# An adaLN block in float32: the order of the prologue's loads and of its first normalised rows

## The edit

The loads are dealt out anew over the two queues: SyncE's now issues both first parts of x, the identity, the first pair's query and key weights, the second third of `wmod`, the value weights, the rest of x and the last third of `wmod` with the mask, while ScalarE's issues only c and the first third of `wmod`. The last two thirds of `wmod` have a semaphore each. On DVE the statistics of tiles 0 and 1 now precede the three small operations on c, and the copy of the transposed modulation stands between the first and the second pair of rows. For batches 0 and 1 the transposes go to four separate banks, one for each batch and half of the features; ScalarE scales and shifts the left half, DVE the right one. The second third of the modulation goes to bank 7 and waits for that bank's copy. GpSimd's instructions are the same.

```diff
--- before.py
+++ after.py
@@ -134,7 +134,11 @@
         pT_bank, oT_bank, out_bank = bank[5], bank[6], bank[7]
 
 
-        zT_bank = [[bank[3], bank[4], bank[5], bank[6]], [bank[0]] * B]
+        def zT_bank(layer, b, k):
+
+            if layer == 1:
+                return bank[0][:, k * S:(k + 1) * S]
+            return bank[3 + 2 * b + k][:, 0:S] if b < 2 else bank[3 + b][:, k * S:(k + 1) * S]
         gu_banks = ((bank[1], bank[2]), (bank[3], bank[4]))
 
         down_bank = [(bank[5], 0), (bank[5], D), (bank[6], 0), (bank[6], D),
@@ -145,7 +149,7 @@
 
         x_in = [sem(f"x_in{i}") for i in range(3)]
         ident_in, mask_in, c_in = sem("ident_in"), sem("mask_in"), sem("c_in")
-        wmod_in = [sem(f"wmod_in{i}") for i in range(2)]
+        wmod_in = [sem(f"wmod_in{i}") for i in range(3)]
         wqk_in, wv_in, wo_in, wffn_in = sem("wqk_in"), sem("wv_in"), sem("wo_in"), sem("wffn_in")
         exp_c, silu_ready = sem("exp_c"), sem("silu_ready")
         mod_psum, mod_copied = sem("mod_psum"), sem("mod_copied")
@@ -158,7 +162,7 @@
         x2_ready = sem("x2_ready")
         z_ready = sem("z_ready")
         zT_ready = sem("zT_ready")
-        haff_ready = sem("haff_ready")
+        haff_ready, haff_right = sem("haff_ready"), sem("haff_right")
         hT_hi, hT_ready = sem("hT_hi"), sem("hT_ready")
         zeros, acc_zero = sem("zeros"), sem("acc_zero")
         wqk_split = sem("wqk_split")
@@ -212,12 +216,15 @@
             def load_ffn(pair):
                 sp.dma_start(wffn_raw[:, :], wffn[:, bass.ds(pair * FFN_STEP, FFN_STEP)]).then_inc(wffn_in, 16)
 
-            sp.dma_start(cT_sb[:, :, :], cT).then_inc(c_in, 16)
             load_x(0, slice(0, 2))
             load_x(1, slice(2, 4))
+            sp.dma_start(ident[:, :], identity).then_inc(ident_in, 16)
             load_qk(0)
+            sp.dma_start(wmod_sb[:, :, 2 * D:4 * D], wmod[:, :, 2 * D:4 * D]).then_inc(wmod_in[1], 16)
+            load_v(0)
             load_x(2, slice(4, NT))
-            load_v(0)
+            sp.dma_start(wmod_sb[:, :, 4 * D:6 * D], wmod[:, :, 4 * D:6 * D]).then_inc(wmod_in[2], 16)
+            sp.dma_start(mask_sb[:, :], mask).then_inc(mask_in, 16)
             load_o(0)
             load_ffn(0)
 
@@ -405,7 +412,7 @@
 
             def modulation(third, ps):
 
-                pe.wait_ge(wmod_in[1], 16)
+                pe.wait_ge(wmod_in[third], 16)
                 for k in range(KT):
                     last = pe.matmul(ps[0:B, :], sc[:, k, :], wmod_sb[:, k, third * 2 * D:(third + 1) * 2 * D],
                                      start=(k == 0), stop=(k == KT - 1))
@@ -425,7 +432,7 @@
                 pe.wait_ge(z_ready, B * layer + b + 1)
                 for k in range(KT):
                     for t in range(2):
-                        last = pe.transpose(zT_bank[layer][b][:, k * S + t * P:k * S + (t + 1) * P],
+                        last = pe.transpose(zT_bank(layer, b, k)[:, t * P:(t + 1) * P],
                                             z_rows(layer, 2 * b + t)[:, k * P:(k + 1) * P], ident[:, :])
                 last.then_inc(zT_ready, 1)
 
@@ -434,7 +441,8 @@
             pe.wait_ge(ident_in, 16)
             transpose_rows(0, 0)
             transpose_rows(0, 1)
-            modulation(1, bank[6])
+            pe.wait_ge(modT_ready, 1)
+            modulation(1, bank[7])
 
             def chunk(c, pair, half, i):
 
@@ -620,25 +628,19 @@
 
         @block.scalar
         def _(act):
-            cols = (slice(0, 2 * D), slice(2 * D, 6 * D))
-            act.dma_start(wmod_sb[:, :, cols[0]], wmod[:, :, cols[0]]).then_inc(wmod_in[0], 16)
-            act.dma_start(ident[:, :], identity).then_inc(ident_in, 16)
+            act.dma_start(cT_sb[:, :, :], cT).then_inc(c_in, 16)
+            act.dma_start(wmod_sb[:, :, 0:2 * D], wmod[:, :, 0:2 * D]).then_inc(wmod_in[0], 16)
             act.wait_ge(c_in, 16)
             act.activation(silu_c[:, 0, :], cT_sb[:, :, :].rearrange("p k b -> p (k b)"), ACT.Exp, scale=-1.0)\
                .then_inc(exp_c, 1)
-            act.dma_start(wmod_sb[:, :, cols[1]], wmod[:, :, cols[1]]).then_inc(wmod_in[1], 16)
-            act.dma_start(mask_sb[:, :], mask).then_inc(mask_in, 16)
 
             def modulate(layer, b):
 
-                if layer == 0 and b == 0:
-                    act.wait_ge(modT_ready, 1)
                 act.wait_ge(zT_ready, B * layer + b + 1)
                 if B * layer + b >= 2:
                     act.wait_ge(hT_ready, B * layer + b - 1)
                 for k in range(KT):
-                    last = act.activation(haff[:, b % 2, k, :], zT_bank[layer][b][:, k * S:(k + 1) * S],
-                                          ACT.Identity, scale=modT[:, 2 * layer + 1, k, b:b + 1],
+                    last = act.activation(haff[:, b % 2, k, :], zT_bank(layer, b, k), ACT.Identity, scale=modT[:, 2 * layer + 1, k, b:b + 1],
                                           bias=modT[:, 2 * layer, k, b:b + 1])
                 last.then_inc(haff_ready, 1)
                 act.wait_ge(haff_ready, B * layer + b + 1)
@@ -650,9 +652,19 @@
                 act.activation(mod_rows[:, third * 2 * D:(third + 1) * 2 * D], ps[0:B, :], ACT.Copy)\
                    .then_inc(mod_copied, 1)
 
-            modulate(0, 0)
-            modulate(0, 1)
-            copy_modulation(1, bank[6])
+            def modulate_half(b):
+
+                act.wait_ge(modT_ready, 1)
+                act.wait_ge(zT_ready, b + 1)
+                act.activation(haff[:, b, 0, :], zT_bank(0, b, 0), ACT.Identity,
+                               scale=modT[:, 1, 0, b:b + 1], bias=modT[:, 0, 0, b:b + 1]).then_inc(haff_ready, 1)
+                act.wait_ge(haff_ready, b + 1)
+                act.wait_ge(haff_right, b + 1)
+                act.activation(hT[0][:, :, b * S:(b + 1) * S], haff[:, b, :, :], ACT.Copy).then_inc(hT_hi, 1)
+
+            modulate_half(0)
+            modulate_half(1)
+            copy_modulation(1, bank[7])
 
             def chunk_copy(c, half, i):
 
@@ -810,15 +822,27 @@
                    .then_inc(modT_ready, 1)
 
 
+            ln_stats(0, 2, {0: x_in[0]})
             dve.wait_ge(exp_c, 1)
             link(dve.tensor_scalar(silu_c[:, 1, :], silu_c[:, 0, :], 1.0, None, ALU.add))
             link(dve.reciprocal(silu_c[:, 0, :], silu_c[:, 1, :]))
             dve.tensor_tensor(silu_c[:, 2, :], silu_c[:, 0, :], cT_sb[:, :, :].rearrange("p k b -> p (k b)"),
                               ALU.mult).then_inc(silu_ready, 1)
-            ln_stats(0, 4, {0: x_in[0], 2: x_in[1]})
+            ln_stats(2, 2, {2: x_in[1]})
             ln_root(0, 4)
-            ln_rows(0, 0, 4)
+            ln_rows(0, 0, 2)
             copy_modT(0, bank[7])
+            ln_rows(0, 2, 2)
+
+            def modulate_half(b):
+
+                dve.wait_ge(modT_ready, 1)
+                dve.wait_ge(zT_ready, b + 1)
+                dve.tensor_scalar(haff[:, b, 1, :], zT_bank(0, b, 1), modT[:, 1, 1, b:b + 1],
+                                  modT[:, 0, 1, b:b + 1], ALU.mult, ALU.add).then_inc(haff_right, 1)
+
+            modulate_half(0)
+            modulate_half(1)
             h_lo(0, 0)
             h_lo(0, 1)
```

## The program it belongs to

```python
mod = (_silu(L0_c) @ L0_wmod).reshape(4, 6, 1, -1)       # c is 4 x 256, wmod 256 x 1536
sa, ca, ga, sb, cb, gb = (mod[:, i] for i in range(6))
ga = (2 * (ga >= 0) - 1) * jnp.maximum(jnp.abs(ga), 0.25)
gb = (2 * (gb >= 0) - 1) * jnp.maximum(jnp.abs(gb), 0.25)
h = _layernorm(x, axis=-1) * (1 + ca) + sa
x = x + ga * _L0_attn_ref(h, Wq, Wk, Wv, Wo)             # 16 heads of 128, window mask with global tokens
h = _layernorm(x, axis=-1) * (1 + cb) + sb
x = x + gb * _L0_ffn_ref(h, w_gate, w_up, w_down)        # silu(gate) * up, hidden size 1024
```

## The kernel as it stood

| what | value |
|---|---|
| time, median of 3 runs | 407.63 us (406.12 to 408.15) |
| the profiled execution's own time, and its span | 408.08 us, 406.3 us |
| PE busy | 384.2 us, 95% of the span |
| DVE, ACT, POOL busy | 64%, 49%, 47% of the span |
| PE's share of the chain that ended last | 89% |
| mean granted TensorE clock | 0.99 |

### Profiler output for the unedited kernel

The page is one execution under the profiler, slowest core; times in us unless marked ns, Lnnn a source line. Parts: engine busy times, 40 slices in busy tenths (PEclk is TensorE's granted clock), DMA queues, the critical chain, the costliest instruction groups (busy, mean ns, idle before and its releaser), DMA issues.

```text
span 406.3 us, 8573 instructions
## 1 busy us (share of the span) xinstructions
PE 384.2 (95%) x2812; PEld 358.8 (88%) x2812; DVE 258.1 (64%) x808; ACT 200.5 (49%) x540; POOL 189.9 (47%) x282
## 2 busy tenths in 40 slices
PE   2399999999999999999999999999999699999996
PEld 2257999999999999899999999998999599999996
DVE  2774666666666666666666666666676948662643
ACT  1157655555565555555555555556546434242430
POOL 0537763366246535533652565255446454413250
PEclk9999999999999999999999999999999979999999
DMA  7700013200300030011003000301100000000001
GB/s 229 277 1 2 1 28 125 97 28 0 119 0 26 0 116 0 26 46 70 26 0 116 0 26 0 116 0 26 39 0 2 2 0 2 2 27 2 26 2 53
DMA packets 7344, 16.82 MB, mean 41 GB/s; under 512 B 916, under 2 KB 2204, under 8 KB 7196
## 3 DMA queue, kind: packets, MB, share of 16 engines
q1 hardware_dynamic: 6336, 13.64, 10.5%
q10 hardware_dynamic: 988, 2.92, 2.1%
HBM read 15.50 MB, written 1.06 MB: 41 GB/s over the span
## 4 chain that ended last, share of the span: by engine, by line
PE 89%; DVE 6%; DMA 2%; ACT 1%; issue 1%; SPq 0%; DVEq 0%
PE bank L191 27%; PE bank L192 27%; PE bank L193 27%; DMA x_sb<-in_x 2%; PE bank L484 2%; PE bank L486 2%; PE bank L485 2%; PE bank L487 2%; PE bank L410 1%; PE bank L428 1%; DVE root L783 1%; DVE acc L794 1%; DVE root L784 1%; DVE root L782 0%; DVE pT_lo L860 0%
## 5 line engine op out<-in xcount | busy, mean ns | idle before, releaser
L673 ACT ACTIVATE prob<-prob,nmax 128x176 f32<-128x176 f32 (+1 forms) x128 | 59.9, 469 | 89.3 <-DVE nmax L846 89.3
L277 POOL TENSOR_TENSOR prob<-prob,rinv 128x176 f32<-128x176 f32 x64 | 30.8, 482 | 132.3 <-DVE rinv L854 132.3
L860 DVE TENSOR_TENSOR pT_lo<-bank,pT_hi 128x432 fp32r<-128x432 f32 x64 | 38.9, 608 | 30.3 <-ACT pT_hi L679 30.3
L191 PE MATMUL bank<-hT_hi,wqk_hi 128*128 128x512 f32 x128 | 53.5, 418 | 0.0
L192 PE MATMUL bank<-hT_lo,wqk_hi 128*128 128x512 f32 x128 | 50.2, 392 | 0.0
L193 PE MATMUL bank<-hT_hi,wqk_lo 128*128 128x512 f32 x128 | 50.0, 390 | 0.0
L834 DVE TENSOR_TENSOR qkT_lo<-bank,qkT_hi 128x512 fp32r<-128x512 f32 x64 | 43.7, 684 | 6.5 <-ACT qkT_hi L666 6.5
L679 ACT ACTIVATE pT_hi<-bank 128x432 fp32r<-128x432 f32 x64 | 33.9, 529 | 24.9 <-PE bank L487 24.9
L846 DVE CUSTOM_DVE_ANT_0 prob<-bank,mask_sb 128x176 f32<-128x176 f32 (+1 forms) x128 | 43.6, 378 | 0.1
L666 ACT ACTIVATE qkT_hi<-bank 128x512 fp32r<-128x512 f32 x64 | 38.1, 595 | 10.1 <-PE bank L193 10.1
L854 DVE RECIPROCAL rinv<-rsum 128x2 f32<-128x2 f32 x64 | 10.6, 166 | 46.8 <-ACT prob L673 46.6
(11 more groups left out here) (115 smaller groups left out, 1218.5 us busy)
## 6 DMA issues: line engine op xcount, KB each, us to landing
wqk_raw<-in_wattn SPq DMA_DIRECT2D x8, 512.0 KB, 4.5
wffn_raw<-in_wffn SPq DMA_DIRECT2D x8, 384.0 KB, 3.3
wv_raw<-in_wattn SPq DMA_DIRECT2D x8, 256.0 KB, 4.7
wo_raw<-in_wattn SPq DMA_DIRECT2D x8, 256.0 KB, 2.7
wmod_sb<-in_wmod ACTq DMA_DIRECT2D x1, 1024.0 KB, 12.6
gates_bc<-gates_scratch ACTq DMA_DIRECT2D x1, 1024.0 KB, 4.7
out<-acc SPq DMA_DIRECT2D x8, 128.0 KB, 2.0
wmod_sb<-in_wmod ACTq DMA_DIRECT2D x1, 512.0 KB, 6.4
```

What stands on the lines that cost most here:

```text
L191: pe.matmul(psum, a_hi, b_hi, start=first, stop=False)
L277: pool.tensor_tensor(prob[:, r, 0, 0:REACH], prob[:, r, 0, 0:REACH], rinv[:, r, 0:1].broadcast_to([P, REACH]), ALU.mult)
L673: act.activation(p, p, ACT.Exp, bias=nmax[:, i % 2, t:t + 1], scale=-1.0, accum_out=rsum[:, i % 2, t:t + 1]).then_inc(exp_done, 1)
L860: dve.tensor_tensor(lo, pT_bank[:, 0:S + REACH], f(hi), ALU.subtract).then_inc(pT_lo, 1)
```

## On the chip

Change in run time: -0.76%.

| | before | after |
|---|---|---|
| time, median of 9 runs each | 407.71 us (406.12 to 408.26) | 404.15 us (403.69 to 405.67) |
| the profiled execution's own time, and its span | 408.08 us, 406.3 us | 404.15 us, 402.4 us |
| ratio after to before | | 0.9924, 95% interval 0.9906 to 0.9942 |
| PE busy | 384.2 us | 383.5 us |
| first chunk starts | 23.16 us | 19.43 us |

The kernel is faster by 0.8%, or 2.4 to 3.8 us by the interval. PE's work is as long as before; the first chunk starts 3.73 us sooner, and the distance stays: the transposes of batch 2 stand at 29.64 us before and 25.90 us after (3.74 us).

The account below looks back on a forecast made before the run. PE is nearly always busy from its first chunk on, so that chunk's start, 23.2 us in, sets the time. 2.3 to 2.5 us less, minus 0.2 us, gives about 2.3 us less: 405.3 us, range 404.0 to 406.8.

Parts of the forecast that it names:

- the place: Start of PE's first chunk, 23.2 us in: the change acts through it, and PE carries about 2.3 us to the end.
- the arrival of x: Tiles 2 and 3 of x, loaded for DVE's statistics: only 1.1 MB shares the path ahead, landing about 2.3 us sooner.
- the cost of GpSimd's splits taken as unchanged: GpSimd's splitting, from about 9 us, stretches DVE's small steps as before; PE's transposes start at about 15.4 us.
- the second pair of rows: DVE's rows behind the modulation copy: they wait for it, some 0.2 us more for PE.
- the modulation taken at its old length: PE's second third of the modulation, ahead of the first chunk: 3.43 us, or 5.37 us with PE's transposes.
- the halved scaling gains nothing: Halved scale and shift behind the transposes: no gain, as PE's transposes and modulation, 5.37 us, end after the split rows.
- The ways to the other side: Strongest case against the forecast, late loads or GpSimd catching the root: 408.3 us; chance of slower 0.06.
- late loads behind one queue: Loads: one queue carries nearly all, so x, the value weights or wmod's second third come later.
- splits that catch every step of the root: DVE's root: GpSimd's earlier start catches every step, eats the gain and adds 0.7 us, giving 408.3 us.

## Review

### Why the prediction was right on direction and range, and 1.2 us short

**The measured outcome and its main cause.** The change made the kernel 0.8% faster, 404.15 us after 407.71 us. The cause is the order of the loads: put into the old kernel by itself it gave a ratio of 0.9937 (0.9917 to 0.9957), and everything else of the change without it gave 1.0000 (0.9978 to 1.0021). Which of the moved loads counts was not tried. The new order works in two ways. Tiles 2 and 3 of x, the last that the first rows need, are in use 2.58 us sooner (6.71 instead of 9.29 us). And DVE's root (the integer guess and the three Newton steps, up to the first normalised row) begins 2.73 us sooner, while GpSimd's splits of the first pair's weights begin only 2.06 us sooner, so that three of its nine Newton instructions fall beside the splits where seven did. PE's first chunk starts at 19.43 instead of 23.16 us, and a PE that is busy 95% of the span carries that to the end.

**Right: the place.** The prediction put the effect in the start of the first chunk and let PE carry it through. The chunk moved by 3.73 us, the transposes behind it by 3.74 us, the time by 2.4 to 3.8 us. From the start of the chunk to the end of the span 383.1 us passed before and 383.0 us after, and 382.4 to 383.2 us in the five other kernels that were traced.

**Right: the arrival of x.** The prediction took the bytes that the queues had moved and expected x 2.3 us sooner, once 1.1 MB had passed. The load of tiles 2 and 3 landed 5.3 us after its issue, at about 6.5 us (9.27 us before), when the queues had moved about 1.1 MB (the slices of its DMA view summed up to there). DVE, busy with its operations on c, took the tiles up at 6.71 us, so the statistics gained 2.58 us. The start of the root gained 2.73 us, since only two of the four tiles are left to be aggregated behind these statistics (0.25 instead of 0.38 us).

**Wrong: the cost of GpSimd's splits taken as unchanged.** This is the step that failed. The prediction moved the splits from 11.56 us to about 9 us and kept the stretched steps as they were, which put PE's transposes at about 15.4 us. They started at 13.70 us. The split moved by 2.06 us only, to 9.50 us, and the root by 2.73 us; its length fell from 4.94 to 3.48 us. So 1.46 us were missed here, the largest miss. That it is GpSimd that makes the root long is shown by one added wait that holds its splits back until the first pair of normalised rows is written: the root then takes 2.18 us both in the changed kernel (chunk at 17.93 us, ratio 0.9895) and in the kernel before (chunk at 19.53 us, ratio 0.9913). With x as late as ever, that one wait was worth as much as the change.
The Trainium skill, on the page "SBUF — State Buffer", section "Who interferes with whom", says that DVE and GpSimd share a pair of ports that is locked for a whole instruction, for which a DVE instruction with two inputs in SBUF contends with a GpSimd instruction that reads SBUF, and that whichever comes second is fully blocked. The traces agree: a Newton instruction of 0.16 us took 1.13 us when it began 0.15 us after GpSimd's 1.27 us one, and 0.16 us when it began in a gap between two of GpSimd's.

**Wrong, and against the first miss: the second pair of rows.** The prediction charged 0.2 us for the copy of the modulation ahead of it. From PE's first transpose to its modulation 1.87 us passed before and 2.92 us after, so 1.05 us were lost. It isn't the copy (0.14 us): the second pair (1.83 us) now runs beside a split too, where in the old kernel the splits had ended (17.57 us) before it began. With the loads in their old order and all else as in the change, the copy stood ahead of the pair as well, the splits had ended, the pair took 0.72 us, and 1.87 us passed again.

**Wrong: the modulation taken at its old length.** From its start to the first chunk it took 3.43 us before and 2.81 us after. Its matmuls do not have one duration. In three windows of the changed kernel (start and end, length, PE busy, granted clock, DMA share, GB/s):

```profile
16.60:18.30 1.70, 1.70 (x4) 1.00 0.53 163
18.30:19.40 1.10, 1.10 (x3) 1.00 0.00 0
30.60:32.60 2.00, 2.00 (x7) 1.00 0.00 0
```

A window of the old kernel, and the later matmuls of the same shape in the changed one:

```profile
22.20:23.10 0.90, 0.90 (x2) 1.00 0.00 0
...
30.69 1.88 PE L417 MATMUL bank<-wmod_sb,silu_c 128*4 128x512 f32 x4
```

The granted clock reads 1.00, the level of 2.4 GHz, in all of them. Yet in the changed kernel the first two of these matmuls took 0.81 and 0.85 us to the next one, and four of the same shape, on the last third of `wmod`, took 1.88 us from 30.69 us on, or 0.47 us each. In the old kernel the last two of the four took 1.76 us up to the chunk, in the changed one 1.15 us, in the others that were traced 1.31 to 1.77 us where the chunk followed at once. The loads are not the reason, as the old kernel's last two ran at the slow pace with no load under way (DMA share 0.00). Why the fast pace set in where it did was not tried, so the 0.62 us stay unexplained.
The Trainium skill, on the page "TensorE: Matmul & The Clock Gate", section "What's actually happening", says that TensorE's array runs at 1.2 GHz by default and at 2.4 GHz once it has been active. Matmuls that take 0.47 us after 0.85 us would fit that, but the granted clock of these rows does not show it.

**The account.** From 23.16 to 19.43 us: root's start -2.73, root's length -1.46, first pair of rows up to PE's start +0.03, transposes +1.05, modulation -0.62, together -3.73 us. The prediction had 2.46 us less up to the first transposes and 0.2 us more behind them, 2.26 us in all. The misses are 0.27 us for the start of the root, 1.46 us for its length and 0.62 us for the modulation on one side, 0.85 us for the transposes and 0.03 us on the other, together 1.47 us. The forecast of 405.3 us was 1.15 us above the median; that it is no further off owes something to the 0.85 us, which went against the larger misses.

**Right: the halved scaling gains nothing.** Dividing the scale and shift of the transposed rows between ScalarE and DVE was to gain nothing, because PE's transposes and modulation end later than the split rows. With the scaling of both halves back on ScalarE the rows were ready at 19.23 us, PE at 19.70 us, and the ratio to the old kernel was 0.9912 (0.9879 to 0.9945), no worse than the change's 0.9924.

**The ways to the other side.** The prediction named late loads behind one queue, and splits that catch every step of the root. Neither came: x was earlier, GpSimd began on the value weights at 13.37 instead of 15.61 us, PE did not wait for the second third of `wmod`, and six of the nine Newton instructions ran ahead of the splits.

### What to carry to other kernels

A chain of tiny DVE instructions is cheap only while GpSimd is silent: count how many of them start beside a GpSimd instruction, and when an edit moves both engines, move each by its own releaser instead of moving the overlap as a block. Before loads are reordered, try one semaphore that holds GpSimd's bulk work until the chain is through: here it took the old kernel from 407.45 to 404.10 us, and the changed one from 404.15 to 402.67 us (there the intervals of the two ratios still overlap). The held work then falls on whatever DVE does later, so look at that stage too. Split work over two engines only where its end is what the next engine waits for.

### What the runs showed of the hardware that was not expected

- The length of the root goes by the lead that its start has over GpSimd's first split, and in jumps. With leads of 0.58, 0.79, 1.14, 1.46 and 1.65 us it took 4.93, 4.94, 3.94, 3.48 and 2.51 us (one trace of each kernel), by how many instructions started beside the splits and which fell into the short gaps between GpSimd's: 0.19 us of lead were worth 0.97 us at the upper end.
- It isn't only DVE instructions with two tensors that stand still: the rows (one tensor and two scalars of each partition) took 2.03 us for two beside the splits, 0.74 us without them. The two small copies of the modulation out of PSUM took 0.15 us each from 13.47 us on, beside a split of 0.66 us that had started at 13.37 us, and 0.15 us each in the old kernel with GpSimd idle.
- The 4 KB load of c, issued at 0.75 us in both kernels, landed after 1.6 us when it was first on SyncE's queue and after 4.2 us when it was first on ScalarE's with the loads of x on the other. PE did not wait for it, as the modulation weights came later (8.28 us).
